# Router logits of an attention + mixture-of-experts kernel: the normed rows become the stationary operand, the bias is added by VectorE

## The chip, the cores and the metric

One core of a Trainium2 chip runs the whole program as one launch. The metric is device time in microseconds (us), the median of several runs. The before-kernel took 2018.11 us (three runs, 2016.38 to 2018.18). One further execution was profiled; all rows below come from it.

## What is computed

Two layers in a row over x (2 batches of 2048 rows, 512 wide). First a gated cross attention to a context of 154 rows with 16 heads, then a gated expert layer: a router gives each row 8 scores, each of 8 experts takes the 1024 rows that score highest for it, and adds its result, weighted by the score, to those rows. Cut to the part that matters:

```python
x = x + tanh(g_xattn[0]) * attention(layernorm(x), ctx_1024, ...)
n = layernorm(x).reshape(-1, 512)                 # 4096 rows
logits = n @ router_w + router_b                  # 4096 x 8, all float32
scores = softmax(logits, axis=-1)
G, idx = top_k(scores.T, 1024)                    # per expert
... relu(n[idx] @ w1 + b1) @ w2 + b2, times G, added back at idx ...
x = x + tanh(g_ffn[0]) * y
```

The change concerns the line of `logits` alone.

## The kernel before, in words

The program has two parts, one after the other. `attention_block` (L112 on) makes the attention result and the router logits; `experts_block` (L1122 on) makes the softmax, finds the rows of each expert by a search over thresholds, and runs the eight experts. A part begins only when all engines have finished the one before. The router logits stay in SBUF between the two, as `router_logits`, 128 partitions x 32 row tiles x 8 experts.

The attention part works on eight blocks of 512 rows (four tiles of 128). Each engine has one list of instructions written out by hand: a loop over the blocks g, and in it 20 slots i, five for each of four chunks of four heads. Engines wait for one another only through semaphores, and each works through its own list in order. In one pass over the 20 slots the engines work at several blocks at once: softmax weights and values of block g, output projection, residual, second layer norm and router of block g-1, queries and row maxima of blocks g+1 and g+2.

- TensorE (PE in the rows), loop at L1074: logits of one tile (L885, and L890 for the last 26 context rows of four heads, every fifth slot), row maxima `p_max` (L940), values (L904 to L911), transposes of values, queries and normed rows (L975, L931, L1011), the projection (L991 to L993).
- ScalarE (ACT), loop at L531: two exponentials for each logits tile (L462, L463), copies out of PSUM: `values_hi` (L481), `x_T` (L486).
- VectorE (DVE), loop at L769: maxima (L605), values (L618, L620), `values_lo` (L628), residual (L634), the statistics of both layer norms.
- GpSimd (POOL): the low half of the exponentials (L420), small steps of the layer norms.

Buffers are short: two PSUM banks for the logits tiles, two tiles for the exponentials, two banks for the maxima, one bank `p_transposed` (`ptr`) for all transposes and one bank `p_out` (`pw`) for the projection, the transposed normed rows and the router.

The router of block g-1 goes as follows. In slots 13 to 15 the four tiles of normed rows are transposed, and ScalarE copies them to `x2t` (`x_T` in the rows), 128 features x 4 chunks x 512 rows. In slots 17 and 18 TensorE runs `router(g, c)` (L1014), one product for each chunk of 128 features, two in each slot:

```python
done = pe.matmul(pw[0:E, :], rw[:, c, :], x2t[:, c, :], start=c == 0, stop=c == DC - 1)   # L1018
```

The router weights (128 x 8) are stationary, the 512 rows stream; the result has 8 partitions x 512 rows, the wrong way round. A float32 product is issued as two passes, each a weight load (PEld) and a streaming (PE), so a block has 8. In slot 18 ScalarE then adds the bias while it copies the result to `router_rows` (`router_rows`, L489, its instruction at L492). In slot 0 of the next pass TensorE turns it round by four transposes of 8 x 128 (`router_T`, L1022, L1028), and VectorE copies 128 x 32 numbers to `router_logits` (`router`, L649, L653). The bank `ptr` is held for that, so the transposes of the fourth chunk of values wait for this copy (`r_free`, L971); and the bank `pw` is held until ScalarE's copy is made, so the projection's first product in slot 2 waits for that (`r_rows`, L983).

Since the last step falls in slot 0 two passes after the block's own, VectorE and TensorE make BLKS + 2 passes (L769, L1074). For the last block all this is the end of the part: nothing else is left to do there.

SyncE (SP) issues the loads. Six small loads at the start share one semaphore, `s_small`; the router bias is one of them (L301), 8 partitions x 1 number. ScalarE's tanh (L455) and TensorE's bias products for the keys (L845 to L851) wait for all six.

Of the kernel before, what the change touches and what calls it, by code (L numbers as in the profile page):

```python
# [111 lines left out]
def attention_block(nc, io, keep):  # L112

    with ExitStack() as ctx:
# [6 lines left out]
        def sem(name):  # L121
# [29 lines left out]
        x2t = sb("x2_T", [P, DC, TB])  # L151
        rr = sb("router_rows", [E, TB])
        tgbo = sb("gated_b_o", [P, D])
        rw = sb("router_w", [P, DC, E])
        rb = sb("router_b", [E, 1])
        gate = sb("attn_gate", [P, 1])
# [67 lines left out]
        w_full, w_free = sem("out_full"), sem("out_free")  # L224
        r_full, r_rows, r_full_T, r_free = (sem(n) for n in (
            "router_full", "router_rows_out", "router_T_full", "router_free"))

# [58 lines left out]
        def _(sp):  # L286
# [11 lines left out]
            with nc.allow_non_contiguous_dma(reason="small rows, once"):  # L298
                sp.dma_start(gate[:, :], io["g_attn"].rearrange("(o n) -> o n", o=1).broadcast_to([P, 1])).then_inc(s_small, 16)
                sp.dma_start(tgbo[:, :], io["bo"].rearrange("(o n) -> o n", o=1).broadcast_to([P, D])).then_inc(s_small, 16)  # L300
                sp.dma_start(rb[:, :], io["rb"].rearrange("(n o) -> n o", o=1)).then_inc(s_small, 16)  # L301
            sp.dma_start(rw[:, :, :], io["rw"].rearrange("(k p) n -> p k n", p=P)).then_inc(s_small, 16)
# [136 lines left out]
        def _(act):  # L439
# [48 lines left out]

            def router_rows(g):  # L489

                act.wait_ge(r_full, g + 1)
                act.activation(rr[:, :], pw[0:E, :], ACT.Identity, bias=rb[:, :]).then_inc(r_rows, 1)  # L492

            def context_values_out(b, z):
# [36 lines left out]
            for g in range(BLKS + 1):  # L531
                for i in range(SLOTS_OF_BLOCK):
# [16 lines left out]
                    for t in range(TT):  # L549
                        if i == NORMED_AT[t] and exists(g - 1):  # L550
                            normed(g - 1, t)
                    if i == ROUTER_AT[-1] and exists(g - 1):
                        router_rows(g - 1)

        @block.vector
        def _(dve):
# [92 lines left out]
            def router(g):  # L649

                dve.wait_ge(r_full_T, g + 1)
                first = (g // B) * TT + (g % B) * (S // P)
                dve.tensor_copy(logits[:, first:first + TT, :],  # L653
                                ptr[:, 0:TT * E].rearrange("p (t e) -> p t e", e=E)).then_inc(r_free, 1)

# [112 lines left out]
            gate_scale(0)  # L768
            for g in range(BLKS + 2):  # L769
                for i in range(SLOTS_OF_BLOCK):  # L770
# [21 lines left out]
                    if i in QUERIES_AT and exists(g + 2):  # L792
                        queries_low(g + 2, QUERIES_AT.index(i))
                    if i == 0 and exists(g - 2):
                        router(g - 2)
                    maxima(1)
                    if i == STAGE_AT and exists(g + 1):
                        stage_maxima(g + 1)
# [26 lines left out]
        def _(pe):  # L825
# [129 lines left out]
            def values_T(g, c):  # L955

                pe.wait_ge(o_free, (g * DC + c) * 2 + 2)
                if c == 0 and g == 0:
                    pe.wait_ge(q_free, 2 * TT)
                elif c == 0:  # L960
                    pe.wait_ge(v_free, g * DC)
                elif c == 1 and exists(g + 2):
                    pe.wait_ge(q_free, (g + 3) * TT)
                elif c == 1:
                    pe.wait_ge(v_free, g * DC + 1)
                elif c == 2 and g > 0:
                    pe.wait_ge(x_free, g * TT)
                elif c == 2:
                    pe.wait_ge(mt_ready, g + 2)
                elif g > 0:  # L970
                    pe.wait_ge(r_free, g)  # L971
                else:
                    pe.wait_ge(v_free, DC - 1)
                for t in range(TT):
# [3 lines left out]
            def project(g, t, c):  # L978

                if c == 0:  # L980
                    at_least(pe, w_free, g * TT + t)
                    if t == 0:
                        at_least(pe, r_rows, g)  # L983
                    if t == 0 and g == 0:
                        pe.wait_ge(scl_ready, 3)
                        pe.wait_ge(wo_hi_done, 1)
                        pe.wait_ge(wol_ready, DC)
# [25 lines left out]

            def router(g, c):  # L1014

                if c == 0:
                    pe.wait_ge(x_free, (g + 1) * TT)
                done = pe.matmul(pw[0:E, :], rw[:, c, :], x2t[:, c, :], start=c == 0, stop=c == DC - 1)  # L1018
                if c == DC - 1:
                    done.then_inc(r_full, 1)  # L1020

            def router_T(g):  # L1022

                pe.wait_ge(r_rows, g + 1)
                if exists(g + 1):
                    pe.wait_ge(v_free, (g + 1) * DC + 3)
                for t in range(TT):
                    done = pe.transpose(ptr[:, t * E:(t + 1) * E], rr[:, t * P:(t + 1) * P], ident[0:E, 0:E])  # L1028
                done.then_inc(r_full_T, 1)

# [42 lines left out]
            pe.wait_ge(v_out, 2 * B)  # L1073
            for g in range(BLKS + 2):  # L1074
                for i in range(SLOTS_OF_BLOCK):
# [20 lines left out]
                    maxima(1)  # L1096
                    if i == 0 and exists(g - 2):
                        router_T(g - 2)
                    if i == 1 and exists(g - 1):
# [666 lines left out]
```

## Time and profile before

| | |
|---|---|
| median of three runs | 2018.11 us (2016.38 to 2018.18) |
| the profiled execution, whole | 2015.62 us |
| its span, first to last instruction | 2013.9 us |
| PE busy | 1842.0 us (91%), 10242 instructions |
| PE weight loads busy | 1417.2 us (70%) |
| DVE, ACT, POOL busy | 813.0, 644.1, 738.3 us (40, 32, 37%) |

A time in a timeline row is the instruction's start, counted from the start of the span; then come its duration, the engine, the line of the code, the operation, the tiles (out<-in) and the shapes; "x4" means four in a row were merged, and the duration is from the first start to the last end. In brackets stands how long the engine was idle before, and what ended it. A PE duration holds the way through the array, so that successive products overlap; how fast they follow one another is read from their starts. The granted TensorE clock is 1.00 at 2.4 GHz and 0.50 at 1.2 GHz.

### The profile page before, as it was taken

To read this page: it belongs to the slowest core of one execution; us is meant where nothing else is said; L and a number is where in the kernel's file an instruction comes from. 1 tells how busy PE (TensorE), PEld (TensorE's weight loads), DVE (VectorE), ACT (ScalarE), POOL (GpSimd) and SP (SyncE) were. 2 spreads that over 40 slices of the span, in tenths; PEclk is the share of its full clock that TensorE was granted. 3 is DMA by queue.
4 is the path that set the end of the run, shared out by engine and by line. 5 is a ranking of instruction groups with operands and counts; after the bars stand their busy time and mean duration, and the time that the engine had idled before them with its cause. 6 is when DMAs were issued, how large, how long until landed. Compare 5 with 4: busy or idle time off the path is not lost.

```text
span 2013.9 us, 28052 instructions
## 1 busy us (share of the span) xinstructions
PE 1842.0 (91%) x10242; PEld 1417.2 (70%) x10242; DVE 813.0 (40%) x1598; ACT 644.1 (32%) x976; POOL 738.3 (37%) x518
## 2 busy tenths in 40 slices
PE   7678888886289999999999999999999999999997
PEld 4245444443168888888888888888888888888885
DVE  4687777654724223323322432242233223323221
ACT  2376666662022231133123213312321231232111
POOL 2166666673053452145034314503430541244011
PEclk8679999988589999999999999999999999999998
DMA  4323333322032333134033313312330441233011
GB/s 154 90 78 117 117 117 117 96 85 85 21 120 74 82 101 75 32 101 114 11 71 104 83 14 106 106 32 60 102 97 1 105 111 42 48 101 82 6 21 21
DMA packets 142424, 156.06 MB, mean 77 GB/s; under 512 B 16554, under 2 KB 94762, under 8 KB 142302
## 3 DMA queue, kind: packets, MB, share of 16 engines
q1 hardware_dynamic: 127966, 120.71, 19.6%
q0 software_dynamic: 14336, 33.56, 8.5%
q8 instruction: 96, 1.57, 0.3%
q14 instruction: 26, 0.21, 0.0%
HBM read 106.89 MB, written 33.55 MB: 70 GB/s over the span
## 4 chain that ended last, share of the span: by engine, by line
PE 72%; DVE 2%; POOL 1%; issue 0%; DMA 0%; ACT 0%; DVEq 0%; POOLq 0%
PE p_hidden L1694 12%; PE p_results L1707 12%; PE p_hidden L1696 12%; PE p_hidden L1695 12%; PE p_results L1709 12%; PE p_results L1708 12%; PE p_tokens_T L1682 1%; PE p_counts L1643 1%; PE p_counts L1662 0%; PE p_counts L1682 0%; DVE carried L1462 0%; DVE gathered L1457 0%; POOL out_rows L1307 0%; DVE gathered L1470 0%; DVE onehot_p L1540 0%
## 5 line engine op out<-in xcount | busy, mean ns | idle before, releaser
L1568 DVE CAST hidden_hi<-hidden 128x512 fp32r<-128x512 f32 x256 | 127.5, 498 | 988.9 <-ACT hidden L1372 988.9
L1372 ACT ACTIVATE hidden<-p_hidden,b_T 128x512 f32<-128x512 f32 x256 | 176.3, 689 | 1042.3 <-PE p_hidden L1696 1042.3
L1291 POOL TENSOR_TENSOR weights_lo<-weights_raw,weights_hi 128x1024 fp32r<-128x1024 f32 x128 | 308.3, 2412 | 334.5 <-ACT weights_hi L1367 334.0
L1707 PE MATMUL p_results<-weights_hi,hidden_hi 128*128 128x512 f32 x1024 | 405.6, 396 | 0.0
L1694 PE MATMUL p_hidden<-tokens_hi,weights_hi 128*128 128x512 f32 x1024 | 400.0, 391 | 1.5 <-DVE tokens_lo L1575 1.5
L1695 PE MATMUL p_hidden<-tokens_lo,weights_hi 128*128 128x512 f32 x1024 | 399.3, 390 | 0.0
L1696 PE MATMUL p_hidden<-tokens_hi,weights_lo 128*128 128x512 f32 x1024 | 399.3, 390 | 0.0
L1709 PE MATMUL p_results<-weights_hi,hidden_lo 128*128 128x512 f32 x1024 | 399.2, 390 | 0.0
L1708 PE MATMUL p_results<-weights_lo,hidden_hi 128*128 128x512 f32 x1024 | 399.0, 390 | 0.0
L1307 POOL DMA_INDIRECT out_rows<-results,index_scatter x64 | 100.3, 1567 | 493.0 <-ACT results L1384 477.3
L420 POOL TENSOR_TENSOR probs<-exps,probs 128x512 f16<-128x512 f32 x160 | 188.9, 1185 | 137.1 <-ACT probs L463 135.3
L1694 PEld LDWEIGHTS p_hidden<-tokens_hi,weights_hi 128*128 128x128 f32 x1024 | 192.7, 188 | 43.2 <-POOL weights_lo L1291 1.9
L1709 PEld LDWEIGHTS p_results<-weights_hi,hidden_lo 128*128 128x128 f32 x1024 | 192.2, 188 | 41.1
L1696 PEld LDWEIGHTS p_hidden<-tokens_hi,weights_lo 128*128 128x128 f32 x1024 | 192.7, 188 | 40.2
L1695 PEld LDWEIGHTS p_hidden<-tokens_lo,weights_hi 128*128 128x128 f32 x1024 | 192.8, 188 | 39.9
L1708 PEld LDWEIGHTS p_results<-weights_lo,hidden_hi 128*128 128x128 f32 x1024 | 192.5, 188 | 38.0
L1707 PEld LDWEIGHTS p_results<-weights_hi,hidden_hi 128*128 128x128 f32 x1024 | 192.3, 188 | 37.7
L1570 DVE TENSOR_TENSOR hidden_lo<-hidden,hidden_hi 128x512 fp32r<-128x512 f32 x256 | 177.3, 693 | 8.8
L1367 ACT ACTIVATE weights_hi<-weights_raw 128x1024 fp32r<-128x1024 f32 x128 | 135.0, 1055 | 13.9 <-DMA weights_raw<-in_w 13.8
L462 ACT ACTIVATE exps<-p_logits,exp_scale 128x512 f32<-128x512 f32 x160 | 110.2, 689 | 70.4 <-PE p_logits L885 37.6
L605 DVE TENSOR_REDUCE max_logit<-p_max 128x2 f32<-128x308 f32 x240 | 107.7, 470 | 30.6 <-PE p_max L940 27.3
L1299 POOL DMA_INDIRECT gathered<-normed_rows,index_gather x60 | 60.3, 1004 | 153.5 <-PE p_tokens_T L1682 99.5
(262 smaller groups left out, 1937.6 us busy)
## 6 DMA issues: line engine op xcount, KB each, us to landing
weights_raw<-in_w SPq DMA_DIRECT2D x256, 256.0 KB, 2.9
x_in<-in_x SPq DMA_DIRECT2D x8, 1024.0 KB, 5.4
x_rows<-in_x SPq DMA_DIRECT2D x8, 1024.0 KB, 5.6
q_stack<-q_hi SPq DMA_DIRECT2D x64, 128.0 KB, 2.9
out_rows<-x_rows SPq DMA_DIRECT2D x8, 1024.0 KB, 4.2
normed_rows<-x_normed SPq DMA_DIRECT2D x8, 1024.0 KB, 4.4
q_stack<-q_lo SPq DMA_DIRECT2D x32, 128.0 KB, 2.8
q_stack<-in_wkv SPq DMA_DIRECT2D x4, 512.0 KB, 4.9
```

The source lines that it names most:

```text
L420: pool.tensor_tensor(pp[:, 1, c % 2, s, :], es[:, n % EXPS, :], pp[:, 0, c % 2, s, :], ALU.subtract).then_inc(p_lo, 1)
L1291: pool.tensor_tensor(wl[:, c, :], raw[:, c % RING, :], wh[:, c, :].bitcast(F32), ALU.subtract).then_inc(w_lo, 1)
L1367: act.activation(wh[:, c, :], raw[:, c % RING, :], ACT.Copy).then_inc(w_hi, 1)
L1372: act.activation(hf[:, s % 2, :], p1[:, s % 2, :], ACT.Relu, bias=b1t[:, bass.ds(e * FC + s % FC, 1)]).then_inc(relu_done, 1)
L1568: order.mark(dve.tensor_copy(hh[:, s % 2, :], hf[:, s % 2, :]))
L1570: dve.tensor_tensor(hl[:, s % 2, :], hf[:, s % 2, :], hh[:, s % 2, :].bitcast(F32), ALU.subtract).then_inc(lo_done, 1)
L1694: pe.matmul(p1[:, s % 2, :], wh[:, c, cols], xh[:, tb, k, :], start=k == 0, stop=False)
L1695: pe.matmul(p1[:, s % 2, :], wh[:, c, cols], xl[:, tb, k, :], start=False, stop=False)
L1696: done = pe.matmul(p1[:, s % 2, :], wl[:, c, cols], xh[:, tb, k, :], start=False, stop=k == DC - 1)
L1707: pe.matmul(py[:, t, :], hh[:, s % 2, tok], wh[:, c, D:2 * D], start=c == 0, stop=False)
L1708: pe.matmul(py[:, t, :], hh[:, s % 2, tok], wl[:, c, D:2 * D], start=False, stop=False)
L1709: done = pe.matmul(py[:, t, :], hl[:, s % 2, tok], wh[:, c, D:2 * D], start=False, stop=c == FC - 1)
```

## The change

The normed rows become the stationary operand, 128 rows x 128 features at a time, and the router weights stream, 8 columns. The products of row tile t write 8 columns of `p_out`, with the rows in the partitions: four products for each tile, sixteen for a block, tiles 0 and 1 in slot 17 and tiles 2 and 3 in slot 18. The bias is loaded into all 128 partitions, and VectorE adds it while it copies the logits out, now in slot 19 of the same pass. ScalarE's copy, the four transposes, the tile `router_rows` and two semaphores are gone. The projection in slot 2 waits for VectorE's add in place of ScalarE's copy; the transposes of the fourth chunk of values wait for the third chunk's `values_lo`. VectorE and TensorE make one pass less over the slots.

```diff
-        rr = sb("router_rows", [E, TB])
-        rb = sb("router_b", [E, 1])
+        rb = sb("router_b", [P, E])
...
-                sp.dma_start(rb[:, :], io["rb"].rearrange("(n o) -> n o", o=1)).then_inc(s_small, 16)
+                sp.dma_start(rb[:, :], io["rb"].rearrange("(o n) -> o n", o=1).broadcast_to([P, E])).then_inc(s_small, 16)
...
-            def router_rows(g):
-
-                act.wait_ge(r_full, g + 1)
-                act.activation(rr[:, :], pw[0:E, :], ACT.Identity, bias=rb[:, :]).then_inc(r_rows, 1)
...
-                    if i == ROUTER_AT[-1] and exists(g - 1):
-                        router_rows(g - 1)
...
             def router(g):
 
-                dve.wait_ge(r_full_T, g + 1)
+                dve.wait_ge(r_full, g + 1)
                 first = (g // B) * TT + (g % B) * (S // P)
-                dve.tensor_copy(logits[:, first:first + TT, :],
-                                ptr[:, 0:TT * E].rearrange("p (t e) -> p t e", e=E)).then_inc(r_free, 1)
+                dve.tensor_tensor(logits[:, first:first + TT, :], pw[:, 0:TT * E].rearrange("p (t e) -> p t e", e=E),
+                                  rb[:, :].unsqueeze(1).broadcast_to([P, TT, E]), ALU.add).then_inc(r_free, 1)
...
-            for g in range(BLKS + 2):
+            for g in range(BLKS + 1):
...
-                    if i == 0 and exists(g - 2):
-                        router(g - 2)
                     maxima(1)
+                    if i == SLOTS_OF_BLOCK - 1 and exists(g - 1):
+                        router(g - 1)
...
-                elif g > 0:
-                    pe.wait_ge(r_free, g)
                 else:
-                    pe.wait_ge(v_free, DC - 1)
+                    pe.wait_ge(v_free, g * DC + DC - 1)
...
-                        at_least(pe, r_rows, g)
+                        at_least(pe, r_free, g)
...
-            def router(g, c):
-
-                if c == 0:
+            def router(g, t):
+
+                if t == 0:
                     pe.wait_ge(x_free, (g + 1) * TT)
-                done = pe.matmul(pw[0:E, :], rw[:, c, :], x2t[:, c, :], start=c == 0, stop=c == DC - 1)
-                if c == DC - 1:
+                for c in range(DC):
+                    done = pe.matmul(pw[:, t * E:(t + 1) * E], x2t[:, c, t * P:(t + 1) * P], rw[:, c, :],
+                                     start=c == 0, stop=c == DC - 1)
+                if t == TT - 1:
                     done.then_inc(r_full, 1)
-
-            def router_T(g):
-
-                pe.wait_ge(r_rows, g + 1)
-                if exists(g + 1):
-                    pe.wait_ge(v_free, (g + 1) * DC + 3)
-                for t in range(TT):
-                    done = pe.transpose(ptr[:, t * E:(t + 1) * E], rr[:, t * P:(t + 1) * P], ident[0:E, 0:E])
-                done.then_inc(r_full_T, 1)
```

TensorE's loop still calls `router(g - 1, 2 * ROUTER_AT.index(i))` and, after the slot's last maximum, `router(g - 1, 2 * ROUTER_AT.index(i) + 1)`; the argument now counts row tiles. Its call of `router_T` in slot 0 is gone.

## Rows read from the trace of the kernel before

**Rows 1.** The page's second part: TensorE's granted clock in 40 slices.

```profile
PEclk8679999988589999999999999999999999999998
```

**Rows 2.** A window of 50 us: length; PE, PEld, DVE, ACT, POOL busy; clock; DMA, GB/s.

```profile
280.00:330.00 50.00, 42.30 (x441) 24.05 (x441) 38.51 (x89) 32.98 (x56) 32.12 (x30) 1.00 0.44 128
```

**Rows 3.** Timeline, ScalarE, the router's copy one block after that of rows 4.

```profile
330.80 0.68 ACT L492 ACTIVATE router_rows<-p_out,router_b 8x512 f32<-8x512 f32 x1 [1.29 <-PE p_out L1018]
```

**Rows 4.** Timeline, all engines, around the router of one block (slots 17 to 2).

```profile
278.39 1.88 PE L1018 MATMUL p_out<-x_T,router_w 128*8 128x512 f32 x4
...
280.64 0.69 ACT L462 ACTIVATE exps<-p_logits,exp_scale 128x512 f32<-128x512 f32 x1 [2.49 <-PE p_logits L885]
280.77 1.08 DVE L605 TENSOR_REDUCE max_logit<-p_max 128x2 f32<-128x308 f32 x2 [1.22 <-PE p_max L940]
...
281.27 1.02 PE L1018 MATMUL p_out<-x_T,router_w 128*8 128x512 f32 x2
...
282.13 1.02 PE L1018 MATMUL p_out<-x_T,router_w 128*8 128x512 f32 x2
282.99 0.38 PE L890 MATMUL p_logits<-q_stack,k_rest_stack 98*32 98x512 f16 x1
283.19 0.68 ACT L492 ACTIVATE router_rows<-p_out,router_b 8x512 f32<-8x512 f32 x1 [1.29 <-PE p_out L1018]
...
283.64 1.47 DVE L605 TENSOR_REDUCE max_logit<-p_max 128x2 f32<-128x308 f32 x3 [1.79 <-PE p_max L940]
...
283.77 0.66 ACT L462 ACTIVATE exps<-p_logits,exp_scale 128x512 f32<-128x512 f32 x1
...
285.08 2.30 POOL L420 TENSOR_TENSOR probs<-exps,probs 128x512 f16<-128x512 f32 x2 [1.95 <-ACT probs L463]
...
285.99 0.18 DVE L653 COPY router_logits<-p_transposed 128x32 f32<-128x32 f32 x1
...
288.11 0.69 DVE L628 TENSOR_TENSOR values_lo<-p_transposed,values_hi 128x512 f16<-128x512 f32 x1 [0.37 <-ACT values_hi L481]
```

**Rows 5.** Timeline, weight loads of the keys' bias products, first and last pair of 32.

```profile
21.28 0.29 PEld L848 LDWEIGHTS p_logits<-ones_row,values_hi 1*128 1x128 f32 x2 [0.42 <-issue]
...
24.62 0.30 PEld L850 LDWEIGHTS p_values<-ones_row,values_hi 1*128 1x128 f32 x2
```

**Rows 6.** One line's view: the router's own transposes; ns min/median/max, first and last start.

```profile
L1028 PE MATMUL p_transposed<-identity,router_rows x32: 200/202/224, 189.8 to 491.4; 8*128 8x8 f32 x32
```

**Rows 7.** Windows of 1 and 3 us: columns as in rows 2.

```profile
24.00:25.00 1.00, 1.00 (x11) 0.96 (x10) 0.00 (x0) 0.00 (x0) 0.00 (x0) 1.00 1.05 408
25.00:26.00 1.00, 1.00 (x3) 0.48 (x3) 0.93 (x2) 0.00 (x0) 0.00 (x0) 0.51 0.26 96
...
28.00:29.00 1.00, 1.00 (x4) 0.39 (x3) 0.10 (x1) 0.00 (x0) 0.00 (x0) 0.78 0.00 0
...
423.00:426.00 3.00, 1.92 (x21) 1.56 (x22) 0.00 (x0) 2.59 (x5) 2.44 (x3) 0.73 0.00 0
```

**Rows 8.** Timeline: two load-bound float32 passes at the lower clock.

```profile
60.40 0.49 PEld L865 LDWEIGHTS p_values<-powers,ones_row 1*128 1x128 f32 x2 [1.75 <-DVE powers L672]
```

**Rows 9.** Groups by line, 190 to 430 us: VectorE's product from PSUM by a broadcast.

```profile
L620 DVE TENSOR_TENSOR values<-p_values,recip_sum 128x256 f32<-128x256 f32 x42 | 17.8, 425 | 1.4
```

**Rows 10.** Timeline, ScalarE at the start: the tanh that waits for the six small loads.

```profile
18.83 0.20 ACT L455 ACTIVATE attn_tanh<-attn_gate 128x1 f32<-128x1 f32 x1 [6.51 <-DMA router_w<-in_rw]
```

**Rows 11.** Timeline, end of the attention part, and the first instruction of the experts part.

```profile
486.86 3.60 PE L1018 MATMUL p_out<-x_T,router_w 128*8 128x512 f32 x8 [0.69 <-ACT x_T L486]
...
490.50 0.68 ACT L492 ACTIVATE router_rows<-p_out,router_b 8x512 f32<-8x512 f32 x1 [3.69 <-PE p_out L1018]
491.23 0.41 PE L1028 MATMUL p_transposed<-identity,router_rows 8*128 8x8 f32 x4 [0.77 <-ACT router_rows L492]
...
491.68 0.19 DVE L653 COPY router_logits<-p_transposed 128x32 f32<-128x32 f32 x1 [7.82 <-PE p_transposed L1028]
...
492.15 0.21 POOL L1268 MEMSET ones<- 128x128 bf16 x1 [10.24 <-POOLq L114]
```

More of the change, by code:

```diff
@@ L224, in attention_block @@
         w_full, w_free = sem("out_full"), sem("out_free")
-        r_full, r_rows, r_full_T, r_free = (sem(n) for n in (
-            "router_full", "router_rows_out", "router_T_full", "router_free"))
+        r_full, r_free = sem("router_full"), sem("router_free")
         xf = io["x"].rearrange("b s d -> (b s) d")
@@ L1073, in _ @@
             pe.wait_ge(v_out, 2 * B)
-            for g in range(BLKS + 2):
+            for g in range(BLKS + 1):
                 for i in range(SLOTS_OF_BLOCK):
@@ L1096, in _ @@
                     maxima(1)
-                    if i == 0 and exists(g - 2):
-                        router_T(g - 2)
                     if i == 1 and exists(g - 1):
```

## The prediction

> **What bounds the kernel now.** I read the page first. The attention part is about the first quarter of the span, and the clock line shows where TensorE had less than full speed in it [rows 1]: at the start, and once more near the end. The page's chain of waits cannot be used for this change: followed back from the last instruction it ends at GpSimd's first instruction of the experts part [rows 11]. So the attention part has to be read from windows and from timelines.
>
> A window of 50 us in the steady part [rows 2] shows no engine full: 42.3 us PE, 38.5 DVE, 33.0 ACT, 32.1 POOL, at a granted clock of 1.00, the 2.4 GHz level. The limit is the order: engines wait for one another. Two copies of router rows lie 330.80 − 283.19 = 47.61 us apart [rows 3, 4], so one block takes 47.61 us.
>
> The timeline around one router [rows 4] shows what the change touches. While PE runs the router's passes in slots 17 and 18, the other three stand: ACT 2.49 us for the next logits and 1.29 us for the router, DVE 1.22 and 1.79 us for maxima, POOL 1.95 us for ACT. So PE's time in these two slots is on the path of the block, nearly 1:1. Behind it DVE runs with one gap of 0.37 us up to 288.11, where it waits for `values_hi`. How fast the passes follow: 282.13 − 281.27 = 0.86 us for two, 0.43 each, eight of them 3.44 us a block [rows 4].
>
> **The change part by part.**
>
> *PE, slots 17 and 18.* 16 products of two passes are 32 passes, each with its own load of 128 float32 columns and then only 8 streamed columns. The trace has such passes: the 32 bias products of the keys load 128 float32 columns each and stream 128 or 26. Their loads run from 21.28 to 24.62 + 0.30 = 24.92 us, 3.64 / 32 = 0.114 us each [rows 5]; the short ones are no faster than the long ones, so this is the price of the load. From below stand the router's own transposes with 128 loaded and 8 streamed columns: four in 0.41 us [rows 11], one alone 0.20 us [rows 6], so (0.41 − 0.20) / 3 = 0.07 each. But those are single passes, 32 for 32 transposes [rows 6], and the router's products are two-pass like the bias products; I take 0.114, the nearer row. So 32 × 0.114 = 3.64 us replaces 3.44: **+0.2 us a block**, 0.1 in each slot, at the full clock. The work PE does is smaller only in columns.
>
> The Trainium skill, page TensorE: Matmul & The Clock Gate, section Wait — 56ns, not 53.3ns?, gives about 25 ns as the least distance of small matmuls. By it 32 passes would take some 0.8 us, an estimate from that page; rows 5 show 0.114 us for float32 passes, and the measurement decides.
>
> *ACT.* The copy of 283.19 goes; the exponentials that follow start at 283.77 and could start when the last rest product lands, 282.99 + 0.38 = 283.37 [rows 4]. That is 0.4 us won, less the 0.2 of PE: 0.2 us earlier.
>
> *DVE.* The copy of 0.18 us in slot 0 goes, an add comes in slot 19. The nearest rows are the copy itself, 0.18 us with the same 32 columns [rows 4], and a product of 256 columns from PSUM with a broadcast, 425 ns [rows 9]; I take 0.2, nearest in size. It waits for nothing: PE issues the router ahead of the maxima that DVE takes in the same slot. Behind it stand the values and maxima of slot 0, and PE waits for their banks, so what it adds counts: DVE gets 0.2 + 0.02 later, and at 288.11 has only 0.37 of idle. ACT's `values_hi` comes 0.2 earlier. DVE then starts 0.37 − 0.22 = 0.15 us sooner. **At the full clock a block gains 0.15 us**, seven blocks 1.0 us.
>
> *PE, slot 0, and the banks.* Four transposes go, 0.4 us [rows 11], in front of values that wait for POOL, busy from 285.08 for 2.30 us [rows 4]; I count nothing. The projection waits for DVE's add instead of ACT's copy, three slots later, and the fourth chunk's transposes for a copy of the pass before: nothing, covered by those slots.
>
> *The bias load.* 128 rows × 32 bytes in place of 8 × 4, on SP's queue among the small loads. ACT's tanh, which waits for all six, starts at 18.83 [rows 10]; PE needs them at 21.28 [rows 5]. The cover is 2.4 us; without it a later landing would move the whole start. Cost nothing.
>
> *The end of the part.* For the last block all is in series [rows 11]: passes from 486.86, copy 490.50, transposes 491.23, VectorE's copy 491.68 to 491.87. After: 486.86 + 3.64 + about 0.15 for the way out + 0.2 = 490.85. That is −1.0 us at the full clock. One pass less over empty slots costs and gives nothing.
>
> *The clock.* This is the term that I think decides. The trace's only stretch of load-bound float32 passes is the keys' bias. PE was busy throughout, 1.00 us in the window 24 to 25 [rows 7], and directly behind it the granted clock fell to 0.51, the 1.2 GHz level, and was not back until within 28 to 29 [rows 7]. It also fell in the attention part, at 423 to 426, where PE was idle for a third [rows 7]. So a busy PE does not hold the clock if it loads rather than streams. The change makes 3.4 us of steady streaming in each block into two bursts of loads, with about 1 us of other products between them and waits ahead of them. I expect the clock to fall in or behind the first burst. At the lower clock two load-bound passes lie up to twice as far apart (0.49 us for two with the last one's way, 0.29 at the full one) [rows 5, 8]. Bounds for a block: only the work behind the router runs slow, half a microsecond; or both bursts and the products between, 3.64 + 1.0 = 4.6 us, with some of it regained, 4. I take the second burst once doubled, 16 × 0.114 = 1.8 us, because the fall comes behind the work that causes it [rows 7], which favours the second burst over the first. With the 0.15 gained: 1.65 × 7 = **+11.6 us**. In the last block half the burst doubled would cost 0.9 us and use up the 1.0: nothing.
>
> The sum: 2015.62 + 11.6 = 2027.2 us for the profiled execution. The median of before lies 2.5 us above that execution, so 2018.1 + 11.6 = 2029.7 us.
>
> The same page, section What's actually happening, says that a monitor of PE's activity opens and closes the clock gate. By that rule all hangs on whether weight loads count as activity; if they do, the time is that of the first rival, and no row here has 128-row loads alone to tell.
>
> **Rivals.**
>
> 1. *The clock stays.* For it: the bias products have a single row (1x128) [rows 5], so they use little of the array; loads of 128 rows may hold the clock. The steady part stays at 1.00 although PE waits in every block [rows 2]. Against: rows 7. Then seven blocks give −1.0 and the end −1.0: 2016.1 us, no change that can be told (0.2% is about what a measurement of this kernel can tell from none, 4 us).
>
> 2. *Cheap loads: faster.* If the loads of successive tiles overlap as those of the transposes, a pass costs 0.07 us [rows 11] and the clock holds, because the bursts are over sooner. A block's 32 passes take 2.24 us, 1.2 less; with ACT's 0.4 it gains up to 1.6, seven blocks 11.2, the end 486.86 + 2.24 + 0.35 = 489.45 instead of 491.87, 2.4: 2004.5 us. It decides from a pass of about 0.106 us down: there 8 × 32 × 0.008 = 2.0 us join the 2.0 of rival 1. Against: rows 5, two-pass loads in a row at 0.114.
>
> 3. *The clock falls earlier*, ahead of or in the first burst, and stays low over both: 4 − 0.15 = 3.85 us a block, 27 us, 2045 us. For it: PE waits just ahead of the first burst too. Against: the products between the bursts stream.
>
> **How the numbers follow.** The clock falls (forecast): 0.45, with between 0.5 − 0.15 and 4 − 0.15 us a block. Rival 3: 0.08. Rival 1: 0.36. Rival 2: 0.11. The likeliest one's own range, its 8 in 10, is 2021 to 2040. For 8 in 10 the whole range reaches down to rival 1 with the noise of a few microseconds, 2013, and up to 2037; outside lie rival 2 and the worst of the clock. Slower by over 0.2%: 0.45 + 0.08 less the mildest falls, 0.51; same: 0.36 and these, 0.38; faster: rival 2, 0.11.
>
> **What would show it.** Right: L1018 has 256 passes of 8 columns instead of 64 of 512; starts 0.11 us apart at the granted 1.00 and 0.22 at 0.50; windows around slots 17 to 19 with a clock under 1.00 in most blocks; the block longer than 47.61 us by 1 to 3; DVE's add about 0.2 us; the end of the part about 490.9 less its shift at the full clock. Wrong: a clock of 1.00 over the steady part (then rival 1 or 2, told apart by the distance of the passes), a period under 47 us, or waits of DVE in slot 19 for the router.

## The result, and the profile after

The changed kernel took **2031.69 us** (median of four runs, 2031.1 to 2038.3), the kernel before 2017.24 in the same comparison (2015.56 to 2018.18): a ratio of 1.008, 95% interval 1.0058 to 1.0102. It is slower by 0.8%. Forecast were 2029.7 us and a range of 2013 to 2037, with 0.51 on slower. The profiled execution took 2031.63 us whole, 16.0 more than the 2015.62 of before.

First the page: span, busy time, and the granted clock in 40 slices.

```profile
span 2029.9 us, 28356 instructions
PE 1857.9 (92%) x10401; PEld 1454.8 (72%) x10402; DVE 815.8 (40%) x1598; ACT 640.8 (32%) x968; POOL 737.9 (36%) x518
PEclk8678988898579999999999999999999999999998
```

A slice is 50.7 us. Slices 4 to 8, some 150 to 400 us, read 99999 before [rows 1] and 89888 now. PE has 159 instructions more. Two windows of the steady part answer to rows 2 (length; PE, PEld, DVE, ACT, POOL busy; clock; DMA, GB/s):

```profile
230.00:280.00 50.00, 42.41 (x452) 28.38 (x449) 38.06 (x89) 31.79 (x56) 31.54 (x29) 0.93 0.38 122
280.00:330.00 50.00, 42.52 (x424) 28.26 (x423) 36.93 (x86) 30.54 (x53) 30.28 (x29) 0.90 0.37 112
```

The clock is 0.93 and 0.90 where it was 1.00, PE is as busy as before, and DVE, ACT and POOL did less in the same time, because the blocks became longer. The view of the two lines that are new (ns min/median/max, first and last start):

```profile
L1008 PE MATMUL p_out<-router_w,x_T x256: 172/256/379, 184.3 to 508.1; 128*128 128x8 f32 x128
L644 DVE TENSOR_TENSOR router_logits<-p_out,router_b x8: 179/182/193, 192.2 to 508.4; 128x32 f32<-128x32 f32 x8
```

256 passes of 8 columns took the place of 64 of 512, and VectorE's add takes 0.18 us, what its copy took [rows 4]. Where the clock falls is seen in windows around one router, slots 17 to 19:

```profile
280.00:283.50 3.50, 2.53 (x33) 2.11 (x31) 2.71 (x7) 2.35 (x5) 3.50 (x4) 1.00 0.98 291
283.50:287.00 3.50, 3.50 (x30) 3.12 (x29) 1.03 (x3) 1.26 (x2) 1.63 (x3) 0.50 0.88 193
287.00:290.50 3.50, 3.50 (x19) 3.02 (x20) 0.17 (x1) 0.03 (x1) 1.01 (x1) 0.50 0.84 187
```

From 283.5 PE is busy without a break and runs at 0.50, the 1.2 GHz level, for two of these stretches, while DVE and ACT nearly stop. The timeline of the same stretch, all engines:

```profile
282.50 2.53 PE L1008 MATMUL p_out<-router_w,x_T 128*128 128x8 f32 x16
...
285.51 0.69 ACT L460 ACTIVATE exps<-p_logits,exp_scale 128x512 f32<-128x512 f32 x1 [3.16 <-PE p_logits L876]
...
286.45 3.42 PE L1008 MATMUL p_out<-router_w,x_T 128*128 128x8 f32 x16
...
290.47 0.69 ACT L460 ACTIVATE exps<-p_logits,exp_scale 128x512 f32<-128x512 f32 x1 [3.70 <-PE p_logits L881]
290.83 0.48 DVE L596 TENSOR_REDUCE max_logit<-p_max 128x2 f32<-128x308 f32 x1 [3.65 <-PE p_max L931]
291.82 1.15 POOL L418 TENSOR_TENSOR probs<-exps,probs 128x512 f16<-128x512 f32 x1 [3.81 <-ACT probs L461]
292.54 0.18 DVE L644 TENSOR_TENSOR router_logits<-p_out,router_b 128x32 f32<-128x32 f32 x1
```

The first burst begins at the full clock and ends at the low one, the second runs wholly low, 3.42 us for 16 passes. Behind it all three other engines have stood for some 3.7 us; in rows 4 they stood 1.2 to 2.5 us. VectorE's add waited for nothing. The chain is plain in the waits of 190 to 430 us (us in total, times, longest):

```profile
DVE max_logit L596 <- PE p_max L931: 34.6, 33, 3.7
ACT exps L460 <- PE p_logits L881: 19.6, 7, 3.7
```

In the kernel before the same two waits were 19.5 and 2.9 us, and ScalarE waited 6.2 us more for the router, a wait that is gone with its copy:

```profile
DVE max_logit L605 <- PE p_max L940: 19.5, 22, 1.8
ACT router_rows L492 <- PE p_out L1018: 6.2, 5, 1.3
ACT exps L462 <- PE p_logits L890: 2.9, 2, 1.9
```

So VectorE's wait for the maxima grew by 15.1 us in these 240, and ScalarE's for the router and the logits behind it by 10.5 (19.6 less 9.1). And the end of the part, which answers to rows 11:

```profile
501.42 6.99 PE L1008 MATMUL p_out<-router_w,x_T 128*128 128x8 f32 x32 [0.69 <-ACT x_T L484]
508.45 0.19 DVE L644 TENSOR_TENSOR router_logits<-p_out,router_b 128x32 f32<-128x32 f32 x1 [9.78 <-PE p_out L1008]
```

The last block's 32 passes took 6.99 us, twice their price at the full clock, in place of 3.60.

Where the 16.0 us came from, by the start of each block's last copy of normed rows (`x_T`), in us:

| | block 1 | to 2 | to 3 | to 4 | to 5 | to 6 | to 7 | to 8 | last copy to last logits |
|---|---|---|---|---|---|---|---|---|---|
| before | 179.50 | 47.62 | 47.61 | 47.60 | 47.62 | 44.86 | 41.22 | 30.18 | 5.47 |
| after | 180.54 | 48.96 | 49.43 | 50.68 | 50.37 | 47.54 | 41.08 | 32.17 | 7.68 |
| more | 1.04 | 1.34 | 1.82 | 3.08 | 2.75 | 2.68 | −0.14 | 1.99 | 2.21 |

Start 1.0, seven blocks 13.5, end 2.2: 16.8 us more in the attention part. The rest of the program gave back 0.8.

The loss of a block goes with the time that the clock is low in it. In each of the seven blocks ahead of the last the clock falls 1.0 to 4.3 us behind the start of the first burst. It is low for 6.8 us in each of the first two, which lose 1.34 and 1.82 us, and for 10.2 us in each of the next three, which lose 2.68 to 3.08 (one of them with another 3.4 us low, away from the router). Here is the first of either kind, and below it the first five blocks of the kernel before, where the clock does not fall once:

```profile
187.90:194.70 6.80, 6.80 (x55) 4.69 (x55) 3.73 (x10) 3.76 (x7) 3.44 (x4) 0.50 0.74 214
283.50:293.70 10.20, 10.20 (x82) 7.93 (x82) 3.60 (x11) 3.79 (x7) 3.79 (x4) 0.50 0.79 208
```

```profile
175.30:407.20 231.90, 195.47 (x2052) 112.01 (x2051) 178.00 (x414) 155.12 (x265) 150.37 (x137) 1.00 0.39 117
```

### The profile page after: what moved, and what is told of

It is laid out like the page before. It is cut to its first block, busy times and chain, and to the rows that moved or that the text cites. A ratio compares the mean times of both kernels' runs of the same rounds, so it can differ in the third digit from the quotient of the medians.

```text
span 2029.9 us, 28356 instructions
## 1 busy us (share of the span) xinstructions
PE 1857.9 (92%) x10401; PEld 1454.8 (72%) x10402; DVE 815.8 (40%) x1598; ACT 640.8 (32%) x968; POOL 737.9 (36%) x518
## 4 chain that ended last, share of the span: by engine, by line
PE 71%; DVE 2%; POOL 1%; issue 0%; DMA 0%; ACT 0%; DVEq 0%; POOLq 0%
PE p_results L1687 12%; PE p_hidden L1674 12%; PE p_hidden L1675 11%; PE p_hidden L1676 11%; PE p_results L1689 11%; PE p_results L1688 11%; PE p_tokens_T L1662 1%; PE p_counts L1623 1%; PE p_counts L1642 0%; PE p_counts L1662 0%; DVE carried L1442 0%; DVE gathered L1437 0%; POOL out_rows L1287 0%; DVE gathered L1450 0%; DVE onehot_p L1520 0%
```

## The experiments

Two theories stood at first. **CLOCK**: the passes themselves cost hardly more than before, and the falls of the clock that they bring are the loss. **PASSES**: 32 load-bound passes are a longer piece of PE work in two slots in which all others wait for PE, whatever the clock. Block times below are distances of the copies named in the table, from the one profiled execution of each version; version 2 is the kernel of experiment 2, and so on. "A block" without more is one of the distances "to 3", "to 4" and "to 5", in the steady part.

**1. Wide products between the passes.** The changed kernel, with four products of 448 columns behind each row tile; they write the unused columns of the bank and change no result.

```diff
+                for c in range(DC):
+                    last = pe.matmul(pw[:, 64:512], id16[:, :], woh[:, c, 0:448], start=True, stop=True)
                 if t == TT - 1:
-                    done.then_inc(r_full, 1)
+                    last.then_inc(r_full, 1)
```

> The changed kernel with four useless 448-column float16 products behind each row tile of the router, into the unused columns of the same bank: 16 a block, some 0.19 us each, 3.0 us more work for TensorE. Theory CLOCK (the clock falls because the bursts load and hardly stream, and that is the whole loss): the granted clock stays at 1.00 over the steady part, a block takes 47.5 + 3.0 = 50.5 us, about 1 us longer than the changed kernel's mean of 49.6 although 3.0 us of work came on top; total near 2039 us. Theory PASSES (the load-bound passes and the moved waits cost the time at any clock): 3.0 us more in each of eight blocks, 2031.7 + 24 = 2056 us.

Measured: 2052.01 us, ratio to before 1.0173 (1.0152 to 1.0193). That lies between the two expectations and decides neither: the filler did not hold the clock in general. But it did in one block, and that one is worth a look. A window of 50 us, then exactly the block from 286.90 to 336.85:

```profile
230.00:280.00 50.00, 43.72 (x408) 28.01 (x408) 32.12 (x79) 27.47 (x47) 25.59 (x24) 0.86 0.39 117
```

```profile
286.90:336.85 49.95, 42.14 (x454) 27.13 (x452) 37.58 (x88) 31.34 (x55) 30.95 (x28) 1.00 0.38 118
```

With the clock at 1.00 a block took 49.95 us. The filler in it is 16 products of 448 columns. The projection's products of 512 columns, also f16, start 0.22 us apart (294.46, 294.68, 294.90 in the changed kernel's timeline), so 0.19 for 448 and 3.0 us in all, an estimate; without it 46.95 remain, 0.66 less than before. It is one block, but it speaks against PASSES.

**2. The same passes, spread.** The changed kernel with one row tile in each of the slots 16 to 19; the first three tiles no longer wait for the last copy of normed rows.

```diff
-        NORM2_AT, NORMED_AT, ROUTER_AT = (12, 12, 13, 14), (13, 13, 14, 15), (17, 18)
+        NORM2_AT, NORMED_AT, ROUTER_AT = (12, 12, 13, 14), (13, 13, 14, 15), (16, 17, 18, 19)
...
                 if t == 0:
+                    pe.wait_ge(x_free, g * TT + TT - 1)
+                if t == TT - 1:
                     pe.wait_ge(x_free, (g + 1) * TT)
...
-                        router(g - 1, 2 * ROUTER_AT.index(i))
+                        router(g - 1, ROUTER_AT.index(i))
...
-                    if i in ROUTER_AT and exists(g - 1):
-                        router(g - 1, 2 * ROUTER_AT.index(i) + 1)
```

> The changed kernel with the same 32 passes a block, but one row tile (8 passes, 0.9 us) in each of slots 16 to 19 instead of two in slots 17 and 18. Theory CLOCK: other products stream between the short bursts, the clock holds at 1.00 in the steady part, the block takes 47.3 to 47.8 us as before the change; total 2015 to 2021 us, the end of the part still slower by some 2 us. Theory PASSES: same passes, same price, total 2031 us as the changed kernel.

Measured: 2014.33 us, ratio 0.9999 (0.9987 to 1.001): no difference from before. Window, and one of its bursts:

```profile
280.00:330.00 50.00, 43.02 (x476) 28.50 (x476) 41.22 (x97) 34.70 (x61) 33.65 (x31) 1.00 0.44 130
```

```profile
276.22 0.96 PE L1010 MATMUL p_out<-router_w,x_T 128*128 128x8 f32 x8
```

All 32 passes are still there, 8 in 0.96 us, and no burst of the first five blocks runs low. The loss of 0.8% is gone with the falls at the router, as CLOCK says. A block takes 45.83 us, 1.8 less than before, which neither theory had; part of that comes from the new slots, and experiment 5 takes the two apart.

The clock did not hold everywhere. Some 27 us behind the last burst of the first block, with no router pass near, it is low as well:

```profile
213.40:223.50 10.10, 7.98 (x71) 5.68 (x72) 8.53 (x18) 5.75 (x11) 7.22 (x7) 0.50 0.05 15
```

Just ahead of it PE had waited (1.85 us busy of the 3.30 from 210.0 on), and the first distance is 48.53 us. Version 4 has the same from 214.6 to 224.6. Why the clock falls there in these versions, and not in the kernel before, was not tried. And most of the gain is lost again at the end: for 20.5 us from 442 on the clock is low, the last block takes 35.33 us in place of 30.18, and a burst twice as long:

```profile
451.50 1.82 PE L1010 MATMUL p_out<-router_w,x_T 128*128 128x8 f32 x8
```

**3. The old form with one row.** The kernel before, its eight router passes with the same columns, reading one of 128 partitions; the rest of the features is left out of the logits. No weight load of 128 columns is in it.

```diff
-                done = pe.matmul(pw[0:E, :], rw[:, c, :], x2t[:, c, :], start=c == 0, stop=c == DC - 1)
+                done = pe.matmul(pw[0:E, :], rw[0:1, c, :], x2t[0:1, c, :], start=c == 0, stop=c == DC - 1)
```

> The kernel before, with its router's eight 512-column passes reading one row of partitions (one feature of each chunk of 128) instead of 128: it leaves out all but 4 of the 512 features of the router's sum. Same instructions, same columns, same 0.43 us a pass at the full clock. Theory CLOCK, if what holds the clock is the array's rows at work, as the fall behind the one-row bias products suggests: the clock falls around slots 17 to 19 and the block gets 1.5 to 3 us longer with nothing else changed, total 2027 to 2040 us. Theory PASSES: 2017 us, no change.

Measured: 2054.99 us, ratio 1.0197 (1.0178 to 1.0215), worse than the changed kernel and outside what was expected. Window and passes:

```profile
280.00:330.00 50.00, 44.21 (x394) 24.76 (x392) 36.27 (x83) 30.64 (x52) 26.07 (x25) 0.84 0.38 117
```

```profile
289.80 1.88 PE L1018 MATMUL p_out<-x_T,router_w 1*8 1x512 f32 x4
```

At the full clock four passes take 1.88 us, as in rows 4; yet the clock is 0.84 in this window, and the first four distances are 51.7 to 54.4 us. In each of the first five blocks the clock falls while the router's passes run. So it fell here without load-bound passes in the router. Not all of the loss stands at the router: from 272.8 to 283.0, and again from 327.4 to 337.7, the clock is low in the middle of a block, ahead of the passes:

```profile
272.90:283.00 10.10, 8.09 (x73) 5.74 (x74) 8.54 (x18) 5.74 (x11) 7.24 (x7) 0.50 0.02 6
```

What it is in these passes and in those of the changed kernel that brings the clock down was not separated. The number of multiplications alone does not tell it: the changed kernel has as many as the kernel before. PE is busy 44.21 of 50 us here, against 42.30 at a clock of 1.00 in rows 2. The Trainium skill (TensorE: Matmul & The Clock Gate, section What's actually happening) has the gate follow how busy PE has been; with the profile's busy time that does not hold here, and the measurement decides.

**4. Column groups.** The kernel before, its four products written to four groups of 32 columns of the array, so that they need not follow one another; ScalarE copies 104 partitions without the bias, small products with a matrix of zeros and ones (`router_sum`) sum the four and turn the rows round, VectorE adds the bias. The lines that make this matrix and the wider tiles are left out here.

```diff
-                done = pe.matmul(pw[0:E, :], rw[:, c, :], x2t[:, c, :], start=c == 0, stop=c == DC - 1)
+                done = pe.matmul(pw[c * DH:c * DH + E, :], rw[:, c, :], x2t[:, c, :], start=True, stop=True)
...
-                act.activation(rr[:, :], pw[0:E, :], ACT.Identity, bias=rb[:, :]).then_inc(r_rows, 1)
+                act.activation(rr[0:RW, :], pw[0:RW, :], ACT.Copy).then_inc(r_rows, 1)
...
-                    done = pe.transpose(ptr[:, t * E:(t + 1) * E], rr[:, t * P:(t + 1) * P], ident[0:E, 0:E])
+                    done = pe.matmul(ptr[:, t * E:(t + 1) * E], rr[0:RW, t * P:(t + 1) * P], sel[0:RW, :], start=True, stop=True)
```

> The kernel before, with the four chunk products of the router in four column groups of the array (8 of 32 columns each), the four partial sums added by the float32 products that turn the rows round (8 passes with 104 rows in place of four transposes), and the bias added by VectorE in its copy. If column groups run side by side, as the four rest products of the logits do, the router takes 0.9 to 1.1 us a block in place of 3.44, slot 0 gets 0.5 us more. Theory CLOCK with the clock held: block 45.0 to 46.2 us, total 1998 to 2009 us. If the missing streaming lets the clock fall here too: 2012 us or more. Theory PASSES: 2.0 us a block less, 2001 us.

Measured: 2003.84 us, ratio 0.994 (0.9924 to 0.9957), faster than before. Timeline of one block:

```profile
277.36 1.03 PE L1022 MATMUL p_out<-x_T,router_w 128*8 128x512 f32 x4
...
282.19 0.99 PE L1032 MATMUL p_transposed<-router_sum,router_rows 104*128 104x8 f32 x8
```

Four passes in 1.03 us in place of 1.88: two products run side by side. From 230 to 330 the clock is 1.00 and the block 45.87 us; the first distance, with the low stretch named in 2, is 48.59.

**5. Spreading the old form.** The kernel before with one chunk's product in each of the slots 16 to 19; its loop is edited as in 2.

```diff
-        NORM2_AT, NORMED_AT, ROUTER_AT = (12, 12, 13, 14), (13, 13, 14, 15), (17, 18)
+        NORM2_AT, NORMED_AT, ROUTER_AT = (12, 12, 13, 14), (13, 13, 14, 15), (16, 17, 18, 19)
```

> The kernel before with its four router products in slots 16, 17, 18 and 19, one in each, in place of two each in 17 and 18; ScalarE's copy moves to slot 19. Question: where the 1.8 us a block come from that the spread-out version of the changed kernel (45.83 us a block at a clock of 1.00, 47.61 before) won. Theory SPREAD: from the slots alone, since PE's 3.4 us of router are then divided over four slots and two of them have room; the form of the product is of no matter. This run then has 45.8 to 46.2 us a block, a clock of 1.00 in the steady part, and 2015.4 - 7 x 1.6 = 2004, the end of the part as before. Theory FORM: from what the change took away (ScalarE's copy, the transposes, the held banks); this run then stays at 47 to 47.6 us a block and 2012 to 2016.

Measured: 2012.95 us, ratio 0.9982 (0.9971 to 0.9992). A block takes 46.47 us, and the clock is 1.00 between 230 and 330:

```profile
280.00:330.00 50.00, 43.18 (x458) 24.65 (x455) 40.29 (x95) 34.86 (x60) 32.53 (x31) 1.00 0.45 131
```

So of the 1.78 us that version 2 gains, the slots alone give 1.14 (47.61 − 46.47), and the rest, 0.64, belongs to the form. That is 0.66 in experiment 1 by another way. Both theories were half right. It also settles PASSES: in the same slots and at the same clock of 1.00, the 32 new passes make a block 0.64 us shorter than the 8 old ones, not longer. The total shows less than the blocks do: the profiled execution, 2008.26 us, is the shortest of ten, which go up to 2015.68 at mean clocks of 0.956 down to 0.950.

**6. Column groups in one go.** Version 4 with all four products in slot 17 and ScalarE's copy in slot 18.

```diff
-        NORM2_AT, NORMED_AT, ROUTER_AT = (12, 12, 13, 14), (13, 13, 14, 15), (17, 18)
+        NORM2_AT, NORMED_AT, ROUTER_AT = (12, 12, 13, 14), (13, 13, 14, 15), (17,)
...
-                    if i == ROUTER_AT[-1] and exists(g - 1):
+                    if i == ROUTER_AT[-1] + 1 and exists(g - 1):
                         router_rows(g - 1)
...
-                        router(g - 1, 2 * ROUTER_AT.index(i))
+                        for c in range(DC):
+                            router(g - 1, c)
...
-                    if i in ROUTER_AT and exists(g - 1):
-                        router(g - 1, 2 * ROUTER_AT.index(i) + 1)
```

> The version with four column groups, with its four products in one go in slot 17, so that all four can run side by side, and ScalarE's copy in slot 18. Theory FLOOR: both faster versions settle at 45.85 us a block, so something other than PE's router time sets the block there. The products then take 1.0 to 1.3 us a block in place of two pieces of 1.03, the block stays at 45.5 to 45.9 us, the end of the part is 0.5 to 0.9 us shorter: 2002.5 to 2003.8. Theory PE STILL BOUNDS: each microsecond less of router is up to a microsecond less a block; then 44.8 to 45.2 us a block and 1996 to 1999.

Measured: **1999.94 us, ratio 0.9921 (0.9907 to 0.9935)**, the fastest complete version. Timeline:

```profile
273.15 1.05 PE L1022 MATMUL p_out<-x_T,router_w 128*8 128x512 f32 x8
...
277.14 0.99 PE L1032 MATMUL p_transposed<-router_sum,router_rows 104*128 104x8 f32 x8
```

Eight passes in 1.05 us, where four took 1.03 in version 4: all four groups run side by side. Yet a microsecond less of PE gave only 45.87 − 45.31 = 0.56 us a block, between the two expectations. The end, last copy to last logits, fell from 5.18 to 4.20 us.

**7. One burst.** The changed kernel, all 32 passes in slot 18; its loop is edited as in 6.

```diff
-        NORM2_AT, NORMED_AT, ROUTER_AT = (12, 12, 13, 14), (13, 13, 14, 15), (17, 18)
+        NORM2_AT, NORMED_AT, ROUTER_AT = (12, 12, 13, 14), (13, 13, 14, 15), (18,)
```

> The changed kernel with all 32 router passes of a block in one go in slot 18. Theory BEHIND (the prediction's step): the fall comes behind the work that causes it, so that a single burst runs at the full clock, 32 x 0.11 = 3.6 us, and only the products behind it are slow. A block then costs 0.5 to 1 us more than before for the clock: 2019 to 2024. Theory SUM: the clock falls on what a block's burst holds in all, however it is cut; then low stretches come in most blocks as in the changed kernel, at the end of the burst or behind it, 49 to 50.5 us a block, 2028 to 2040.

Measured: 2026.19 us (2019.85 to 2038.34), ratio 1.0056 (1.0037 to 1.0075). Windows over two bursts and what follows them, of the first block and of the third:

```profile
183.00:187.00 4.00, 4.00 (x38) 3.66 (x36) 1.04 (x3) 0.70 (x2) 2.60 (x3) 0.95 0.88 183
187.00:190.00 3.00, 3.00 (x27) 1.47 (x24) 1.92 (x7) 2.06 (x4) 1.16 (x1) 0.50 0.85 201
279.54:282.20 2.66, 2.66 (x27) 2.66 (x25) 1.03 (x3) 0.69 (x2) 2.20 (x2) 1.00 0.93 200
282.20:284.44 2.24, 2.24 (x13) 1.78 (x12) 0.00 (x0) 0.00 (x0) 0.00 (x0) 0.50 0.51 114
```

In the first two blocks the burst runs at the full clock, 0.109 us a pass, and the fall comes as it ends: 47.93 and 48.37 us a block, as BEHIND says. From the third block on the fall comes inside the burst, at 282.2 in the one shown, and blocks of 49.18 and 53.05 us follow, as SUM says; in these two the clock falls once more, 12 and 18 us ahead of the next burst (at 316.3 for 3.4 us and at 364.1 for 10.2 us), so not all of their length is the burst's. In this kernel the fall came late in the burst or as it ended, and one long burst did not escape it.

**8 and 9. A quarter of the router, in either form.** Both leave out three quarters of the features. 8 is the kernel before with only the last chunk's product, 9 the changed kernel with only the first chunk's.

```diff
-                done = pe.matmul(pw[0:E, :], rw[:, c, :], x2t[:, c, :], start=c == 0, stop=c == DC - 1)
                 if c == DC - 1:
+                    done = pe.matmul(pw[0:E, :], rw[:, c, :], x2t[:, c, :], start=True, stop=True)
```

> The kernel before with only the last chunk's product of the router, 2 passes of 512 columns a block in place of 8; it leaves out three quarters of the features of the logits. It tells whether the clock falls because the streaming of the router is gone, or because of the work that was put in its place. Theory WORK IN ITS PLACE: passes that keep PE busy and use little of the array bring the clock down; with the streaming gone and nothing in its place the clock stays at 1.00 in the steady part, a block is shorter, 45.3 to 46.5 us, 1999 to 2006. Theory STREAMING GONE: the 3.4 us of full streaming hold the clock up; without them it falls as in the one-row version, to 0.82 to 0.92 in the windows of 50 us, a block of 47 us or more, 2012 to 2030.

```diff
-                for c in range(DC):
+                for c in range(1):
...
-                                     start=c == 0, stop=c == DC - 1)
+                                     start=True, stop=True)
```

> The changed kernel with only the first chunk of each row tile: 8 load-bound passes a block, 4 in each of two slots, in place of 32; it leaves out three quarters of the features of the logits. Theory WORK IN ITS PLACE: two bursts of 0.45 us in place of 1.8 are too little to bring the clock down; the steady part stays at 1.00, a block takes 45.3 to 46.5 us, 1999 to 2006. Theory STREAMING GONE: the clock falls here as it does in the changed kernel, to 0.85 to 0.93 in most windows of 50 us, a block of 47 us or more, 2012 to 2030.

Measured: 1996.06 us, ratio 0.9905 (0.9876 to 0.9934) for the old form, 1997.49, ratio 0.9912 (0.9884 to 0.9941) for the new one. The window of 280 to 330 us, version 8 and then version 9:

```profile
280.00:330.00 50.00, 41.77 (x461) 25.12 (x460) 42.15 (x100) 34.55 (x59) 34.30 (x33) 1.00 0.46 137
```

```profile
280.00:330.00 50.00, 41.95 (x462) 25.93 (x461) 42.12 (x101) 33.82 (x58) 34.05 (x32) 0.97 0.46 139
```

With the streaming taken away the clock falls for no more than single short stretches (0.93 in the window before this one, in both; the stretch there stands from 258 to 265, away from the router), and with a quarter of the load-bound passes for hardly more: one short fall, at 319.8, stands at a burst. So it was the work put in its place, and its amount in two slots: WORK IN ITS PLACE held. Blocks take 44.8 to 46.2 us even with hardly any router, so from about 45 us on something else sets the block. What that is was not tried.

## Why the prediction was right, and which terms were off

**What bounds the kernel.** Held: PE's time in slots 17 and 18 is what the others wait for. "Nearly 1:1" held down to about 46 us a block: in experiment 4 these slots hold 1.70 us less of PE (twice 1.88 − 1.03), and a block is 1.74 shorter. Below that, a microsecond of PE gave 0.56 (experiment 6).

**The price of a pass.** Taken as 0.114 us from the one-row bias products [rows 5], with 0.07 as the lower end. In the bursts at the full clock starts lie 0.106 to 0.113 us apart, at the low one 0.204 to 0.214. The choice of the nearer row was right, and the second rival (0.07) is out. 32 passes are then about 3.4 to 3.6 us: the predicted +0.2 is rather 0.

**The full-clock gain.** The term −0.15 us a block was mis-sized: experiment 1 (one block) has −0.66, and 2 against 5 (46.47 − 45.83) −0.64 for the form alone. The sum had followed one path, ScalarE to `values_hi`, and missed more than it found; which removed piece gives the 0.5 more was not separated.

**The clock.** The step that decided, and it held: the granted clock fell in or behind the first burst in each of the seven blocks ahead of the last, and in four of them the second burst ran wholly low (3.42 us). Its size was put at +1.8 us a block within 0.5 to 4. The seven blocks lost 13.5 / 7 = 1.93 us net, against the 1.65 forecast; with 0.66 gained at the full clock the fall costs about 2.6 (worked out). So two terms were off in opposite directions, 0.5 and 0.8, and that they nearly cancelled is luck. "If it loads rather than streams" was told too narrowly: in experiment 3 the clock fell with streams of one row too. Rows 7 could not tell the two apart, since the bias products both load and have a single row. That the fall comes behind the work was half right: experiment 7 has it behind a burst and inside one, and in the block shown above it fell within the first burst (2.53 us in place of 1.85).

**The end of the part.** "Half the burst doubled would cost 0.9 us and use up the 1.0: nothing" failed. The whole last burst ran at the low clock, 6.99 us in place of 3.60, and the part's end lost 2.2 us. The clock fell at 498.5, before the burst began, so the passes did not bring it down; windows up to its start and over it:

```profile
500.00:501.42 1.42, 0.73 (x5) 0.33 (x3) 0.00 (x0) 1.11 (x2) 0.00 (x0) 0.50 1.03 385
501.42:508.45 7.03, 6.99 (x32) 6.90 (x32) 0.00 (x1) 0.00 (x0) 0.00 (x0) 0.50 0.15 52
```

PE waits for copies there (0.73 of 1.42 us busy). In versions 2 and 4 too the clock is low over the last passes. In the kernel before it was low from 482.4 to 485.8 and back at 1.00 for the passes from 486.86 on; why it came back there and not here stays open. At the full clock the passes would have taken 3.4 to 3.6 us, and the end about 4.2, an estimate, 1.2 under the 5.47 of before: that is the gain of 1.0 that the prediction had. The term had half a burst doubled; it was all of it.

**The terms costed at nothing.** VectorE's add, 0.18 us, waited for nothing in the steady part. The bias load held as costed; the tanh that waits for it starts 0.68 us later than in rows 10, and PE's bias products, which wait for it too, 0.46 earlier:

```profile
19.51 0.20 ACT L453 ACTIVATE attn_tanh<-attn_gate 128x1 f32<-128x1 f32 x1 [6.89 <-DMA router_w<-in_rw]
20.82 0.29 PEld L839 LDWEIGHTS p_logits<-ones_row,values_hi 1*128 1x128 f32 x2 [0.42 <-issue]
```

The 1.04 us at the start of the first block were not forecast and not settled; that time differs from version to version (177.9 in version 2, 179.9 in version 5), and the bias load is not its cause, since PE's products that wait for it came earlier.

**The rivals.** The first (the clock stays) is out, with 0.90 and 0.93 in the windows. Version 2 comes near its 2016.1 us with 2014.3, but by other terms: its blocks gain 1.14 us from the slots, and its first and last blocks and its end lose by the clock. The second is out by the price of a pass. The third (both bursts slow) came true in part in two blocks, where the first burst ended low (2.53 and 2.06 us): they lost 3.08 and 2.75 us, of 3.85.

**The sum.** 11.6 us forecast, 16.0 in the profiled executions, 14.5 between the medians. Of the 4.4 us that the profiled executions have more, 2.0 are the seven blocks, and the rest was not forecast at all: the start 1.0, the end 2.2, less the 0.8 that the rest of the program gave back. That 2029.7 lies only 2.0 under the result owes 0.9 us to the median of before, which was 2018.1 in the runs shown and 2017.2 in this comparison.

## What to carry to other kernels

Before swapping the operands of a skinny float32 product, count passes with their own weight load, not columns: 32 passes of 8 columns cost as much PE time as 8 of 512 here, and the granted clock fell around them in every block, which everything beside them paid for. Where such work is unavoidable, try it spread over the loop: over four slots in place of two the same passes cost nothing against the kernel before (2014.33 us, ratio 0.9999). If the result has few columns, four products in four column groups of the array ran side by side, and that was the better change here.

## What was not expected of the hardware

- With one-row products in the router the clock was lower than with the load-bound ones: 0.84 from 280 to 330 and +2.0% (experiment 3), against 0.90 and +0.8%, at the same instruction count and columns as before.
- Float32 products in different column groups overlap almost fully: 8 passes in 1.05 us in place of 3.44 (experiment 6). The Trainium skill (TensorEngine Tiling (Array Packing), section Key Properties) says that tiles run loads and products in parallel; the trace agrees, for two-pass float32 products too.
- With wide f16 products between the bursts the clock still fell in most blocks (0.86 in experiment 1's window); with the same passes spread over four slots it stayed up at the router in the first five blocks. Why stays open.
- The clock also fell for some 10 us in the middle of a block, with no router pass near, in versions 2, 3, 4 and 7; in the kernel before it did not fall between 175 and 407 us. A gain that one profiled execution shows in its blocks need not come through in the median (experiment 5).
